# Computing x2 a quarter at a time: its first 128 steps ahead of the recurrence in factored form, the rest between the recurrence's products

**Profile.** One profiled execution on the slowest core, in us unless ns is written; L12 is line 12 of the kernel. 1 busy time (PEld: TensorE's weight loads), 2 busy tenths in 40 slices (PEclk: granted clock), 3 DMA queues, 4 the chain that ended last, 5 costly groups with the idle time before them and its releaser, 6 DMA issues.

```text
span 567.6 us, 31977 instructions
## 1 busy us (share of the span) xinstructions
PE 510.9 (90%) x14200; PEld 429.1 (76%) x14200; DVE 287.8 (51%) x2214; ACT 173.9 (31%) x1128; POOL 21.6 (4%) x33
## 2 busy tenths in 40 slices
PE   4979989999999999999999999999999999999995
PEld 4334458888888888888888888888888888888884
DVE  2142355555555555555555555555555555555553
ACT  3021113333333333333333333333333333333322
POOL 1039100000000000000000000000000000000000
PEclk9978989999999999999999999999999999999999
DMA  7950000000000000000000000000000000000000
GB/s 259 387 190 0 0 3 4 4 13 5 13 4 13 4 14 4 13 5 10 8 3 14 3 14 3 14 3 14 3 14 3 13 5 14 3 11 6 6 13 12
DMA packets 11216, 15.99 MB, mean 28 GB/s; under 512 B 1587, under 2 KB 6978, under 8 KB 11074
## 3 DMA queue, kind: packets, MB, share of 16 engines
q1 hardware_dynamic: 11078, 13.95, 7.4%
HBM read 11.85 MB, written 2.10 MB: 25 GB/s over the span
## 4 chain that ended last, share of the span: by engine, by line
PE 82%; ACT 8%; issue 3%; SPq 3%; DMA 3%; DVE 0%; DVEq 0%
PE bank L653 66%; ACT w_sb L358 8%; PE bank L633 7%; PE bank L589 3%; DMA w_sb<-in_L_cond_W 3%; PE bank L601 2%; SPq L227 2%; PE bank L642 1%; PE bank L628 1%; PE bank L571 1%; PE bank L578 1%; PE bank L515 0%; PE bank L554 0%; ACT xT L315 0%; DVE x2T L446 0%
## 5 line engine op out<-in xcount | busy, mean ns | idle before, releaser
L653 PE MATMUL bank<-w_sb,whp 128*128 128x52 bf16 x6132 | 244.2, 186 | 38.7 <-ACT w_sb L358 38.0
L653 PEld LDWEIGHTS bank<-w_sb,whp 128*128 128x128 bf16 x6132 | 188.5, 96 | 86.8 <-ACT w_sb L358 64.5
L479 DVE TENSOR_TENSOR r_ring<-w_sb 128x4 f32<-128x4 f32 x1022 | 136.6, 164 | 220.9 <-ACT w_sb L358 218.5
L358 ACT ACTIVATE w_sb<-bank 128x4 f32<-128x4 f32 x1024 | 142.2, 174 | 324.7 <-PE bank L653 324.7
L653 PE MATMUL bank<-r_ring,whp 128*128 128x52 bf16 x4096 | 220.7, 186 | 0.0
L653 PEld LDWEIGHTS bank<-r_ring,whp 128*128 128x128 bf16 x4096 | 174.7, 96 | 0.0
L653 PE MATMUL bank<-l_ring,whp 128*128 128x52 bf16 (+1 forms) x2048 | 157.5, 178 | 0.0
L484 DVE TENSOR_TENSOR l_ring<-r_ring 128x4 bf16<-128x4 f32 x1024 | 135.9, 162 | 0.0
L653 PEld LDWEIGHTS bank<-l_ring,whp 128*128 128x128 bf16 x2048 | 122.3, 96 | 0.0
L633 PE MATMUL bank<-xp,wxp 128*128 128x32 bf16 x1536 | 76.2, 176 | 0.0
L633 PEld LDWEIGHTS bank<-xp,wxp 128*128 128x128 bf16 x1536 | 56.2, 95 | 0.0
(11 more groups left out here) (84 smaller groups left out, 147.6 us busy)
## 6 DMA issues: line engine op xcount, KB each, us to landing
w_sb<-in_L_cond_W SPq DMA_DIRECT2D x8, 1024.0 KB, 14.0
x_sb<-in_x SPq DMA_DIRECT2D x4, 512.0 KB, 9.6
out<-o_sb SPq DMA_DIRECT2D x64, 32.0 KB, 1.6
w_sb<-in_L_cond_W SPq DMA_DIRECT2D x1, 256.0 KB
up_sb<-in_L_cond_base_up SPq DMA_DIRECT2D x1, 256.0 KB, 3.1
down_sb<-in_L_cond_base_down SPq DMA_DIRECT2D x1, 256.0 KB, 11.1
wh_sb<-in_L_cond_Wh SPq DMA_DIRECT2D x1, 256.0 KB
wx_sb<-in_L_cond_Wx SPq DMA_DIRECT2D x1, 256.0 KB
```

The costliest lines, as they stand in the source:

```text
L358: nc.scalar.activation(h_ring[:, m, slot(pair, s), 0:B], zt, ACT.Tanh).then_inc(h_ready, 1)
L479: nc.vector.tensor_tensor(r_ring[:, k, q, 0:B], state_before(pair, s, k)[:, 0:B], state_hi_before(pair, s, k)[:, 0:B], ALU.subtract).then_ ...
L653: return nc.tensor.matmul(zbank(p, q, m)[:, col0:col0 + n], whp[part][:, k, P * m:P * (m + 1)], rhs[:, 0:n], start=False, stop=stop, skip_ ...
```

**Timings so far.**

| | value |
|---|---|
| time, median of 3 runs | 568.93 us (568.4 to 570.08) |
| the profiled execution's own time | 569.51 us |
| its span | 567.6 us |
| first step of the recurrence begins (chain of waits) | 79.95 us |
| busy over the span: PE, PEld, DVE, ACT, POOL | 90%, 76%, 51%, 31%, 4% |
| granted TensorE clock 32.9 to 40, 40 to 50, 50 to 78.5 us | 0.75, 0.66, 1.00 |
| granted TensorE clock 78.5 to 84, 84 to 567 us | 0.72, 1.00 |
| DMA rate 10 to 30 us | about 390 GB/s, DMA share 1.05 |

**Task.**

```python
# x2 = x + adapter(x):
c = layernorm(cond) * ln_gamma + ln_beta
h = gelu(c @ W1 + bias1)
w = h @ W2 + bias2
a1, b1, a2, b2 = [t.reshape(B, D, R) for t in split(w, 4)]        # R = 8
u = einsum('btd,bdr->btr', x, a2)
mid = gelu(x @ base_down + einsum('btr,blr->btl', u, b2))
v = einsum('blr,btl->btr', b1, mid)
x2 = x + (x + mid @ base_up.T + einsum('bkr,btr->btk', a1, v))
# out = x2 + recurrence(x2):
xW = x2 @ Wx + b
h_t = tanh(xW[:, t] + h_{t-1} @ Wh)                               # t = 0 .. 511, h_{-1} = cond
out = x2 + hs
```

**Change tried.**

- x2's first 128 steps of all batches (`mid0`, bank 4 and 5) are made ahead of the recurrence without wd and wu: base_down, base_up and the rank-8 factors are applied one after the other. Of these 128 steps, the last part (the v and a1 products of columns 64 to 127 of each batch, and their x2T columns) is done inside tile 0 of the recurrence.
- wd and wu are formed inside tiles 1 and 2, one product of 32 x 128 x 256 in each of their first 8 steps.
- The other three quarters are 12 units (one batch, 128 steps), one for each of tiles 3 to 14: 8 steps with an fp32 product of 128x128x128 each, two Gelu on ScalarE, two sums into x2T on VectorE; and, in step 12 of the tile before, two transposes of x. The input products of that step move to step 13.
- The loads are split and reordered: cond, bias2, W1, gamma, beta, bias1, base_up and b_rnn go to ScalarE's queue; SyncE's has, in this order, one quarter of x, base_down, half of W2 (a2, b2), Wx and Wh, the other half of W2, then the rest of x. GpSimd cuts b_rnn, Wx and Wh into parts earlier. 16 small products are put at the head of TensorE's program.

```diff
+        LOW, UNIT, ROWS_STEP = 1, 3, 12
+        NUNIT = B * (NTT - 1)
+        REST = {2: 2, 4: 5, 6: 6}
+        def unit_of(tile):
+            return 1 + (tile - UNIT) // B, (tile - UNIT) % B
+        def is_unit(tile):
+            return UNIT <= tile < UNIT + NUNIT
...
             w2v = W2.rearrange("(k p) (j n) -> k p j n", p=P, j=NTYPE)
...
+            def load_x(n):
+                sp.dma_start(x_sb[:, :, n], x[:, P * n:P * (n + 1)].rearrange("b p d -> p b d")).then_inc(ld_x[n], 16)
+            def load_w2(h):
+                j = min(HALVES[h])
+                for c in range(NCH):
+                    for k in range(K2):
+                        sp.dma_start(w2_sb[:, k, j:j + 2, CH * c:CH * (c + 1)],
+                                     w2v[k, :, j:j + 2, CH * c:CH * (c + 1)]).then_inc(ld_w2[h][c][k], 16)
+            load_x(0)
+            sp.dma_start(down_sb[:], base_down.rearrange("(k p) n -> p k n", p=P)).then_inc(ld_down, 16)
+            load_w2(0)
+            sp.dma_start(wx_sb[:], Wx.rearrange("(k p) n -> p k n", p=P)).then_inc(ld_rnn, 16)
             sp.dma_start(wh_sb[:], Wh.rearrange("(k p) n -> p k n", p=P)).then_inc(ld_rnn, 16)
-            sp.dma_start(wx_sb[:], Wx.rearrange("(k p) n -> p k n", p=P)).then_inc(ld_rnn, 16)
-            sp.dma_start(b_rows[:], b_rnn.partition_broadcast(NPART)).then_inc(ld_rnn, 16)
+            load_w2(1)
+            for n in range(1, NTT):
+                load_x(n)
...
+            act.wait_ge(upT_psum, 1)
+            nc.scalar.copy(upT[:].rearrange("p k n -> p (k n)"), bank[6][:]).then_inc(upT_ready, 1)
+            act.wait_ge(a2T_psum, 1)
+            nc.scalar.copy(a2T[:].rearrange("p k q -> p (k q)"), bank[7][:, 64:64 + K2 * Q]).then_inc(a2T_ready, 1)
+            for m in range(K2):
+                act.wait_ge(mid_psum, m + 1)
+                nc.scalar.activation(mid0[:, m].rearrange("p b t -> p (b t)"), bank[4 + m][:], ACT.Gelu).then_inc(
+                    mid_ready, 1)
+            act.wait_ge(b1T_psum, 1)
+            nc.scalar.copy(b1T[:].rearrange("p k q -> p (k q)"), bank[7][:, 128:128 + K2 * Q]).then_inc(b1T_ready, 1)
...
+            def fill_mid(tile, m):
+                act.wait_ge(fmid_psum, K2 * (tile - UNIT) + m + 1)
+                nc.scalar.activation(mid_fill[:, m], fmid_out(tile, m), ACT.Gelu).then_inc(fmid_ready, 1)
+            def fill_rows(tile):
+                n, b = unit_of(tile + 1)
+                act.wait_ge(rows_psum, tile + 1 - UNIT + 1)
+                nc.scalar.copy(xT[:, :, b, P * n:P * (n + 1)],
+                               rows_out(tile).rearrange("p (k t) -> p k t", k=K2)).then_inc(rows_moved, 1)
...
+            for c in range(1, NCH):
+                keep_rank(1, c)
+            def mask_v(h):
+                dve.wait_ge(v_psum, h + 1)
+                nc.vector.tensor_tensor(v_sb[:, h],
+                                        bank[6][0:Q, B * HQ * h:B * HQ * (h + 1)].rearrange("p (b t) -> p b t", b=B),
+                                        bmask[0:Q].unsqueeze(2).broadcast_to([Q, B, HQ]), ALU.mult).then_inc(
+                                            v_ready, 1)
+            def make_x2(n, t0, t1):
+                return nc.vector.scalar_tensor_tensor(
+                    out=x2T[:, n].rearrange("p (t b) -> p b t", b=B)[:, :, t0:t1], in0=xT[:, n, :, t0:t1], scalar=2.0,
+                    in1=bank[4 + n][:].rearrange("p (b t) -> p b t", b=B)[:, :, t0:t1], op0=ALU.mult, op1=ALU.add)
+            mask_v(0)
+            for n in range(K2):
+                dve.wait_ge(up_psum, n + 1)
+                make_x2(n, 0, PAIR).then_inc(x2_first, 1)
...
+            def rest_of_first_quarter(i):
+                if i in (0, 3):
+                    make_x2(i // 3, PAIR, 2 * PAIR).then_inc(x2_rest, 1)
+                if i == 4:
+                    mask_v(1)
+                if 5 <= i < 9:
+                    n, quarter = (i - 5) // 2, 2 + (i - 5) % 2
+                    dve.wait_ge(up_psum, K2 + n + 1)
+                    make_x2(n, PAIR * quarter, PAIR * (quarter + 1)).then_inc(x2_rest, 1)
+                if i == 11:
+                    nc.vector.tensor_copy(b2s[Q * A2:Q * (A2 + 1)], fac[Q * B2:Q * (B2 + 1)]).then_inc(a2m_ready, 1)
+                if i >= 12:
+                    b = i - 12
+                    nc.vector.tensor_scalar(facm[Q * A2:Q * (A2 + 1), b], fac[Q * A2:Q * (A2 + 1)],
+                                            bmask[Q * A2:Q * (A2 + 1), b:b + 1], None, ALU.mult).then_inc(a2m_ready, 1)
+            def move_low(which, i):
+                j = i - 3
+                dve.wait_ge(low_psum, B * K2 * which + j + 1)
+                b, k = j // K2, j % K2
+                dst, base = (wd, down_sb) if which == 0 else (wu, upT)
+                nc.vector.tensor_tensor(dst[:, b, k], low_out(LOW + which, j), base[:, k], ALU.add).then_inc(
+                    low_moved, 1)
+            def mask_b1(b):
+                nc.vector.tensor_scalar(b1m[:, b], fac[Q * B1:Q * (B1 + 1)], bmask[Q * B1:Q * (B1 + 1), b:b + 1],
+                                        None, ALU.mult).then_inc(b1m_ready, 1)
+            def fill_x2(tile, n):
+                t, b = unit_of(tile)
+                dve.wait_ge(fup_psum, K2 * (tile - UNIT) + n + 1)
+                nc.vector.scalar_tensor_tensor(
+                    out=x2T[:, n].rearrange("p (t b) -> p b t", b=B)[:, b, P * t:P * (t + 1)],
+                    in0=xT[:, n, b, P * t:P * (t + 1)], scalar=2.0, in1=fup_out(tile, n), op0=ALU.mult,
+                    op1=ALU.add).then_inc(x2_fill, 1)
...
         def _(pe):
+            zeros_h = zeros[:].bitcast(BF16)
+            pe.wait_ge(pool_step, 1)
+            for _ in range(WARM):
+                nc.tensor.matmul(bank[0][:, 0:D], zeros_h[:, 0:P], zeros_h[:, 0:D], start=True, stop=True)
             pe.wait_ge(const_ready, 4)
...
+            def base_up_product(n, k):
+                nc.tensor.matmul(bank[4 + n][:], upT[:, k, P * n:P * (n + 1)],
+                                 mid0[:, k].rearrange("p b t -> p (b t)"), start=(k == 0), stop=False,
+                                 skip_group_check=True)
+            def v_product(h, k):
+                last = nc.tensor.matmul(columns(bank[6][0:Q, B * HQ * h:B * HQ * (h + 1)]), b1T[:, k],
+                                        mid0[:, k, :, HQ * h:HQ * (h + 1)], start=(k == 0), stop=(k == K2 - 1))
+                if k == K2 - 1:
+                    last.then_inc(v_psum, 1)
+            def a1_product(h, n):
+                pe.wait_ge(v_ready, h + 1)
+                nc.tensor.matmul(columns(bank[4 + n][:])[:, :, HQ * h:HQ * (h + 1)], fac[Q * A1:Q * (A1 + 1), P * n:P * (n + 1)],
+                                 v_sb[:, h], start=False, stop=(h == 1), skip_group_check=True).then_inc(up_psum, 1)
...
+            pe.wait_ge(a2T_ready, 1)
+            for k in range(K2):
+                last = nc.tensor.matmul(columns(bank[6][Q * B2:Q * (B2 + 1), :]), a2T[:, k], xT[:, k, :, 0:P],
+                                        start=(k == 0), stop=(k == K2 - 1))
+            last.then_inc(u_psum, 1)
+            w_products(1, 1)
+            pe.wait_ge(u_ready, 1)
+            for m in range(K2):
+                nc.tensor.matmul(columns(bank[4 + m][:]), fac[Q * B2:Q * (B2 + 1), P * m:P * (m + 1)],
+                                 u_sb[Q * B2:Q * (B2 + 1)], start=False, stop=True, skip_group_check=True).then_inc(
+                                     mid_psum, 1)
+            w_products(1, 2)
+            pe.wait_ge(mid_ready, K2)
+            for k in range(K2):
+                base_up_product(0, k)
+            w_products(1, 3)
+            for k in range(K2):
+                base_up_product(1, k)
+            factor_transposes(B1, 1, 128, b1T_psum)
+            pe.wait_ge(b1T_ready, 1)
+            for k in range(K2):
+                v_product(0, k)
+            for n in range(K2):
+                a1_product(0, n)
...
+            def rest_of_first_quarter(i):
+                if i in (0, 1):
+                    v_product(1, i)
+                if i in (4, 5):
+                    a1_product(1, i - 4)
+            def low_product(which, i):
+                b, k = i // K2, i % K2
+                if which == 0:
+                    pe.wait_ge(a2m_ready, b + 2)
+                    left, right = facm[Q * A2:Q * (A2 + 1), b], b2s[Q * A2:Q * (A2 + 1), :]
+                else:
+                    pe.wait_ge(b1m_ready, b + 1)
+                    left, right = b1m[:, b], fac[Q * A1:Q * (A1 + 1), :]
+                if i >= 3:
+                    pe.wait_ge(low_moved, B * K2 * which + i - 2)
+                nc.tensor.matmul(low_out(LOW + which, i), left[:, P * k:P * (k + 1)], right, start=True,
+                                 stop=True).then_inc(low_psum, 1)
+            def unit_product(tile, i):
+                t, b = unit_of(tile)
+                u, n, k = tile - UNIT, i // 2 % K2, i % K2
+                if i == 0:
```

(234 more changed lines are left out.)

162 lines of the change are left out of this document (62 added, 100 removed).

**Forecast.** The prediction took W2's landing at 33 to 34 us, plus 8 us of work, to bound the recurrence's start. From 568.9 us it took 36 gained and added 20 for the steps: 553 us, range 545 to 561.

**Effect.** Run time went down by 2.9%.

The changed kernel took 552.2 us (median of 4 runs, 551.53 to 555.21), the kernel before 569.1 us on the same chip. The ratio is 0.9712 with a 95% interval of 0.9673 to 0.9751: 2.9% faster. The profiled execution took 551.53 us with a span of 549.7 us, against 567.6 us.

A forecast was written before the change was run, and what follows sets the result against it.

The forecast's parts named there:

- the main mechanism: Ahead of the recurrence: it cannot start before all of x2 is there, so preparation lies whole on the path; 36 us gain.
- two terms: The forecast's 36 us gained ahead of the first input product and about 20 us lost in the recurrence's steps.
- its four terms: Costs in the recurrence: unit products 8.5 us, wd/wu and tile 0 steps 6.4, transposes with double input products 4.8, output transposes 1.
- the price in the steps: Recurrence steps: extra work beyond the free room lengthens each step; about 20 us in all.
- 0.16 us of room: Each free step of 0.94 us: 24 products take 0.78, so extra work beyond about 0.16 us lengthens the step.
- the 96 unit steps: Recurrence steps with a 128-column fp32 product of 0.25 us: 0.09 us each beyond the room, 8.5 us.
- the doubled input products: Recurrence steps: twelve double input products and twelve pairs of transposes cost 0.2 us each, 4.8 us together.
- the output transposes beside the units: Recurrence steps where output transposes stand beside units: 1 us.
- the low-rank products: 16 steps forming wd and wu, and four of tile 0: products of 0.48 us, 0.32 each beyond the room, 6.4 us.
- the preparation: Work ahead of the first input product: it would start at about 42.5 us instead of 78.50, a gain of 36 us.
- 8 us of work behind it: After W2 lands at 33 to 34 us: one W product, mask, reduction, transposes, v and a1 products, cut; 8 us.
- the half clock: Work behind W2's landing: 10 to 12 us instead of 8 if part of it runs at half clock.

**Why the prediction was right, and where two of its steps missed.**

The prediction was 553 us and the measurement 552.2. The direction and the main mechanism held, but that the number is this close is luck: two terms were too large, by 9 and by 11 us, and their errors cancel. It counted 36 us gained ahead of the recurrence, less 20 us paid in the steps (its four terms add up to 20.7); the traces show 26.7 less 8.8.

**What held: the main cause.** The recurrence needs only a few columns of x2 to start. Work that stood ahead of its first step was whole on the path; inside, TensorE has time in each step while it waits for the next state. With the units' 96 fp32 products and 24 Gelu (the last three quarters of x2) left out of the steps, the kernel took 551.9 us, as with them. With 32 fp32 products of 512 columns put ahead of the recurrence instead, it took 579.7 us, 27.8 more. That is a third more columns than the units have; for as many as theirs the estimate is 20.7 us. So about 20.7 of the 26.7 us, and more than the whole gain of 17, come from where the products of three quarters of x2 stand. The other 6 us belong to the factored form, to wd and wu formed later and to the load order together. TensorE's busy time is the same in both kernels, 510.9 and 511.1 us.

**What missed: the price in the steps, 20 us against 8.8.** The step that failed was reading the 24 products of a step as 0.78 us of TensorE's time, which left 0.16 us of room in the 0.94 us of a step. The 0.78 of the chain of waits is not issue time: it runs from the release of a step to the last product's end, waits and pipeline ends included. In the steps with a unit, the same 24 take 0.61 us, 25 ns each:

```profile
109.19 0.37 PEld L833 LDWEIGHTS bank<-w_sb,whp 128*128 128x128 bf16 x12
...
109.81 0.30 PEld L803 LDWEIGHTS bank<-xT,wd 128*128 128x128 f32 x2
...
110.14 0.14 PEld L833 LDWEIGHTS bank<-w_sb,whp 128*128 128x128 bf16 x3
```

(The timeline of one unit step: start us, length, engine and line. The step's first weights load at 109.19, the unit's at 109.81, the next step's at 110.14.) So a step has 0.33 us of room, and one fp32 product of 128 columns takes 0.33. The 12 tiles with the 96 unit steps, priced at 8.5 us, cost 0.5 us, and that holds all but one pair of the transposes and all but one of the doubled input products too, priced together at 4.8 us more, and the output transposes beside the units, 1 us. That the room was just full, and no more, is shown by the kernel with each unit product issued twice: 0.20 us more a step, 570.4 us in all.

**What was nearly right: the low-rank products.** The 16 that form wd and wu were priced at 0.32 us a step and cost 0.37, though for another reason than given. With four such steps of the first tile they were to cost 6.4 us; the three tiles cost 7.6, and the first step 0.4 more. Room is larger than assumed and the product dearer (0.62 us in the chain instead of 0.48). In two of the steps TensorE also waited for VectorE, which had an output sum to make before it moved a piece of wd or wu. In the steps with a unit's product issued twice, a second product makes it 256 fp32 columns over 128 rows, and such a step is longer by 0.20 us only. What makes the 32 rows dearer was not isolated.

**What missed: the preparation, 36 us against 26.7.** The prediction took W2's landing as what the rest waits for, with 8 us of work behind it, so the recurrence's first input product at 42.5 us. The 8 us were right: from the last W product at 43.85 us to the first input product at 51.79 it is 7.9. What failed is that this product starts when W2 has landed: W2's packets ended at 31.1 us, earlier than said, but TensorE was 12.8 us behind. With dummy products in its waits the granted clock was 1.00 instead of 0.50 from 10 to 24 us and the first input product started at 45.02 instead of 51.79, with the same loads. Of the 9.3 us by which it came later than predicted, the half clock therefore was 6.8 in the two profiled executions; by the ratios of all executions the dummies brought 3.5 us. The other 2.5 us, and that TensorE still was some 6 us behind the loads at the full clock, were not taken apart: the late start of its chain (beta landed at 8.93 us, W1's product ran at 12.3), the order of its products and the hops between engines all stand there. The prediction knew of the half clock, but put it behind W2's landing (10 to 12 us instead of 8). In the kernel before slow products ahead of 24 us were hidden behind the loads, which ended last there; an unhidden one was new.

**A reading of mine that failed too.** I expected that gamma and beta loaded first would bring 2 us or more. It brought nothing (551.9 us), since bias1 then landed at 11.9 us and held W1's product in beta's place. Small loads issued by ScalarE took long while SyncE's large ones ran: beta's 6.4 us in the changed kernel, bias1's 9.1 us in the one with gamma and beta first. That fits the Trainium skill, page "DMA: Bandwidth & Descriptors", section "Issuing engines are not separate DMA queues", by which loads from several issuing engines run on the same 16 DMA engines and interleave; the DMA share of 1.03 while beta's load was under way agrees.

**What to carry to other kernels.**

Before you price extra work in a loop that waits for its own result, measure the issue rate of its instructions in the timeline (here 25 ns each) and take the room as the period less that; pieces of the chain of waits hold waits and pipeline ends and made the room look half as large here. Once the room is full, everything further is paid in full, so split the work into pieces that fit it, and put into it what stands ahead of the loop. And when a load stops being the bound, look at what it used to hide: here the loads of W2 ended last before the change, and behind them the half clock did not show; after it, the half clock was worth up to 6.8 us.

**What the runs showed of the hardware that I had not expected.**

- Short bf16 products cost alike. Those of 52 columns start 25 ns apart, and the six input products of 32 columns also take 0.15 us. The Trainium skill, page "TensorE: Matmul & The Clock Gate", section "Back-to-back issue gap", gives about 25 ns as an issue floor for up to 64 columns; the trace agrees, with weight loads in between.
- A granted clock of 1.00 at the start of a trace need not be one. In the kernel before it reads 1.00 from 10 to 24 us, but there a bias product's instruction took 7.19 / 8 = 0.90 us, and 1.05 / 2 = 0.52 us in the changed kernel at 26.8 us, at the full clock. The durations decide. The timeline of the kernel before:

```profile
15.04 7.19 PE L547 MATMUL bank<-bias_sb,quadrant 4*128 4x512 f32 x8
```

- In the changed kernel the clock fell at about 7.3 us, behind a wait of 0.67 us, fp32 transposes and a product over 4 rows, and came back only at about 24.3, although TensorE was busy from 10 us on. With bf16 dummies in the waits it did not fall before 44 us in the profiled execution. Which of those instructions decided it was not separated.
